# Power attention's scores over 64-row tiles, and shorter transposes in local attention, in a fused four-layer kernel

## The diff under test

- Queries of power attention: the weights now hold a zero-padded copy for each of four half-groups, so four products (q0 to q3) give tiles in which two heads' bands of a 64-row half are alternately filled and zero; ScalarE copies each result with one instruction over 128 rows. The zeroed buffer and its memsets go.
- Scores of power attention: each product contracts over 64 rows, and successive products use alternate halves of the rows.
- Local attention: the transposes of t=1, y=0 take 64 rows and give 64 columns each.
- Token shift: two products over 64 columns become one over 128.
- The stages, the steps' order and the joins of power attention are written anew.

```diff
 P_STAGES = [
-    "xT xTe g abs min exp ln hgT v",
-    "bc00 e00 s00 ab00 ... bc12 s12 q0 q1 k0 k1 qc0 qc1 lg cum hg hi he vc r1 mid mid2 kc0 lo kc1",
-    "ot1 OT0 rn0 y0 OT1 rn1 y1 x o01 pT03 s13 o02 o03 pT10 bc13 pT11 o10 ... pe12 pe13"]
+    "xT xTe g abs min exp ln hgT v q0 q1 q2 qc0 qc1 qc2 qc3 e00 e01 ab00 ab01 e02 lg cum hg he hi r1 vc mid "
+    "mid2 lo kc0 kc1 u00 m00 rm00 u01 m01 rm01 u02 m02 u03 rm02",
+    "bc00 s00 p00 pT00 pe00 o00 ... pe12 pe13 ot1 rn0 y0",
+    "OT0 OT1 rn1 y1 x o03 pT11 o10 pT12 o11 pT13 o12 o13"]
...
-P_BESIDE = {"dve": [("kc0", "mv", 4), ("rm13", "z", 4), ("pe00", "st", 3)],
+P_BESIDE = {"dve": [("kc0", "mv", 4), ("kc1", "z", 4), ("pe00", "st", 3)],
...
-        pw = dict(wqk=sb("p_wqk", [P, 2, PG, P]), wv=sb("p_wv", [P, D]), wg=sb("p_wg", [P, PH]))
+        pw = dict(wqk=sb("p_wqk", [P, 3 * PG, P]), wv=sb("p_wv", [P, D]), wg=sb("p_wg", [P, PH]))
-        p_qT = sb("p_qT", [P, 2, PH, L])
+        p_qT = sb("p_qT", [P, 2, 2 * PG, L])
...
+                n = W if t and not y else P
                 for j in range(4):
-                    mm = nc.tensor.transpose(PT_PS[:, j * P:j * P + P], f_p[:, t, j, y * P:y * P + P], ident[:])
+                    mm = nc.tensor.transpose(PT_PS[:, j * n:j * n + n], f_p[0:n, t, j, y * P:y * P + P], ident[0:n, 0:n])
...
-                nc.tensor.matmul(bank[1][:, 0:64], shift[:], zt[:, 0, 64:128], start=True, stop=True)
-                nc.tensor.matmul(bank[1][:, 64:128], shift[:], zt[:, 1, 64:128], start=True, stop=False)
-                mm = nc.tensor.matmul(bank[1][:, 64:128], carry[:], zt[:, 0, 64:128], start=False, stop=True)
+                nc.tensor.matmul(bank[1][:, 0:128], shift[:], zt[:, :, 64:128], start=True, stop=False, skip_group_check=True)
+                mm = nc.tensor.matmul(bank[1][:, 64:128], carry[:], zt[:, 0, 64:128], start=False, stop=True,
+                                      skip_group_check=True)
...
-            return 2 * (g // 2) + j % 2, 2 * (g % 2) + j // 2
+            return 2 * (g // 2) + j % 2, g % 2, slice(64 * (j // 2), 64 * (j // 2) + 64)
...
-                pe.wait_ge(*{"q0": dve_p.at(i, "vc"), "q1": act_p.at(i, "qc0"), "k0": act_p.at(i, "qc1"),
-                             "k1": dve_p.at(i, "kc0")}[s])
+                pe.wait_ge(*{"q0": dve_p.at(i, "vc"), "q1": act_p.at(i, "qc0"), "q2": act_p.at(i, "qc1"),
+                             "q3": act_p.at(i, "qc2"), "k0": act_p.at(i, "qc3"), "k1": dve_p.at(i, "kc0")}[s])
                 for g in range(2):
-                    mm = nc.tensor.matmul(bank[0][:, g * L:g * L + L], pw["wqk"][:, "qk".index(k), 2 * y + g, :], p_xT[:],
+                    mm = nc.tensor.matmul(bank[0][:, g * L:g * L + L], pw["wqk"][:, 2 * y + g + (2 * PG if k == "k" else 0), :], p_xT[:],
                                           start=True, stop=True)
...
                 for j in (0, 2, 1, 3):
-                    c, x = p_place(g, j)
-                    mm = nc.tensor.matmul(pair[1][:, j * L:j * L + n], p_qT[:, b, 4 * c + x, t * P:t * P + P],
-                                          p_kT[:, b, c, 0:n], start=True, stop=True)
+                    c, e, r = p_place(g, j)
+                    mm = nc.tensor.matmul(pair[1][:, j * L:j * L + n], p_qT[r, b, 2 * c + e, t * P:t * P + P],
+                                          p_kT[r, b, c, 0:n], start=True, stop=True)
...
-                for x in range(4):
-                    r = slice(32 * x, 32 * x + 32)
-                    op = nc.scalar.activation(p_qT[r, b].rearrange("p (g x) l -> p g x l", x=4)[:, 2 * y:2 * y + 2, x, :],
-                                              bank[0][r, :].rearrange("p (g l) -> p g l", g=2), ACT.Copy)
+                op = nc.scalar.activation(p_qT[:, b, 2 * y:2 * y + 2], bank[0][:].rearrange("p (e l) -> p e l", e=2), ACT.Copy)
...
-                    nc.gpsimd.memset(p_qT[:, int(s[2])], 0.0).then_inc(zeroed, 1)
...
     for h in range(PH):
+        c, e, r = 2 * (h // 8) + h % 2, h // 4 % 2, 2 * (h // 2 % 2) + h // 4 % 2
+        qk[:, 2 * c + e, 32 * r:32 * r + PS] = w[h * PS:(h + 1) * PS].T
+        qk[:, 2 * PG + c, 32 * r:32 * r + PS] = w[D + h * PS:D + (h + 1) * PS].T
```

More of the change, by code:

```diff
@@ L357, in build @@
         f_table = sem("f_table")
-        zeroed = sem("zeroed")
-        pw = dict(wqk=sb("p_wqk", [P, 2, PG, P]), wv=sb("p_wv", [P, D]), wg=sb("p_wg", [P, PH]))
+        pw = dict(wqk=sb("p_wqk", [P, 3 * PG, P]), wv=sb("p_wv", [P, D]), wg=sb("p_wg", [P, PH]))
         consts += [(t[:], "p_" + n) for n, t in pw.items()]
@@ L909, in f_act @@
                     op = nc.scalar.activation(f_pT0[:, g, :, P:P + W],
-                                              PT_PS.rearrange("p (c k) -> p c k", c=4)[:, :, 0:W], ACT.Copy)
+                                              PT_PS[:, 0:4 * W].rearrange("p (c k) -> p c k", c=4), ACT.Copy)
                 else:
@@ L1201, in p_act @@
                 y, = a
-                if i <= 2 and y == 0:
-                    act.wait_ge(zeroed, i)
+                if i == 1 and y == 0:
+                    act.wait_ge(*pe_f.at(2 * NSEQ, "T11"))
                 act.wait_ge(*pe_p.at(i, f"q{y}"))
                 act.wait_ge(*pe_p.at(i - 2, "s" + P_LAST))
-                for x in range(4):
-                    r = slice(32 * x, 32 * x + 32)
-                    op = nc.scalar.activation(p_qT[r, b].rearrange("p (g x) l -> p g x l", x=4)[:, 2 * y:2 * y + 2, x, :],
-                                              bank[0][r, :].rearrange("p (g l) -> p g l", g=2), ACT.Copy)
+                op = nc.scalar.activation(p_qT[:, b, 2 * y:2 * y + 2], bank[0][:].rearrange("p (e l) -> p e l", e=2), ACT.Copy)
             elif k == "e":
@@ L1466, in first @@
                     nc.gpsimd.memset(p_g3[:], 0.0).then_inc(wide_set, 1)
-                elif s == "qT0" or s == "qT1":
-                    if s == "qT1":
-                        pool.wait_ge(*pe_f.at(2 * NSEQ, "T11"))
-                    nc.gpsimd.memset(p_qT[:, int(s[2])], 0.0).then_inc(zeroed, 1)
             def step(ph, s, i):
@@ L1540, in lay_out @@
     w = a["L0_attn_b_W"]
-    qk = np.zeros((P, 2, PG, P), w.dtype)
-    for x in range(2):
-        for h in range(PH):
-            c, r = 2 * (h // 8) + h % 2, 2 * (h // 4 % 2) + h // 2 % 2
-            qk[:, x, c, 32 * r:32 * r + PS] = w[x * D + h * PS:x * D + (h + 1) * PS].T
+    qk = np.zeros((P, 3 * PG, P), w.dtype)
+    for h in range(PH):
+        c, e, r = 2 * (h // 8) + h % 2, h // 4 % 2, 2 * (h // 2 % 2) + h // 4 % 2
+        qk[:, 2 * c + e, 32 * r:32 * r + PS] = w[h * PS:(h + 1) * PS].T
+        qk[:, 2 * PG + c, 32 * r:32 * r + PS] = w[D + h * PS:D + (h + 1) * PS].T
     out["p_wqk"] = qk
```

## The computation

```python
x = x + ssm(layernorm(x)); x = x + ffn(layernorm(x))
x = x + power_attention(layernorm(x)); x = x + ffn(layernorm(x))

# power attention: 16 heads of 8
q, k, v, gate = split(x @ W.T)
log_G = cumsum(log_sigmoid(gate), axis=tokens)
S = q @ k.T                                    # per head, 256 x 256
Z = 2 * log(abs(S) + 1e-7) + log(scale) + log_G[:, None] - log_G[None, :]
P = exp(causal(Z) - rowmax(Z)); y = (P @ v) / sum(P)

# ffn, twice over: 8 heads of 64, window 64
h = shift_token(x); q, k, v = split(h @ wqkv)  # normed, rotary
o = softmax(windowed(q @ k.T)) @ v; x = x + o @ wo
h = layernorm(shift_token(x)) * g + b
a, gt = split(h @ w1 + b1); x = x + (a * gelu(gt)) @ w2 + b2
```

## Baseline

| | before |
|---|---|
| median time, us (3 runs) | 2852.81 (2852.64 to 2854.86) |
| profiled execution: time, span, us | 2858.08, 2856.3 |
| TensorE busy | 2650.9 us, 93% |
| VectorE busy | 2253.8 us, 79% |
| ScalarE busy | 2236.6 us, 78% |
| GpSimd busy | 1220.2 us, 43% |
| granted TensorE clock, mean | 0.98 |

### Its profile

The page is one execution under the profiler, slowest core; times in us unless marked ns, Lnnn a source line. Parts: engine busy times, 40 slices in busy tenths (PEclk is TensorE's granted clock), DMA queues, the critical chain, the costliest instruction groups (busy, mean ns, idle before and its releaser), DMA issues. The chain is left out here.

```text
span 2856.3 us, 55927 instructions
## 1 busy us (share of the span) xinstructions
PE 2650.9 (93%) x18868; PEld 1813.7 (63%) x18868; DVE 2253.8 (79%) x3798; ACT 2236.6 (78%) x6114; POOL 1220.2 (43%) x1089
## 2 busy tenths in 40 slices
PE   6899999789999999999899999997899999999997
PEld 3454454356666666666677777774566666666665
DVE  7999999886677677777689999996767776776774
ACT  5788888467777777777799999994677777777775
POOL 5677777664444444445300000001544444444442
PEclk8999999899999999999999999997999999999999
DMA  3000000000000000000000000000000000000000
GB/s 98 1 1 1 1 1 1 0 1 1 1 1 1 13 14 1 1 1 2 13 14 2 2 2 1 2 2 1 1 1 1 1 1 14 17 5 7 7 7 7
DMA packets 15671, 17.84 MB, mean 6 GB/s; under 512 B 3837, under 2 KB 12862, under 8 KB 15294
## 3 DMA queue, kind: packets, MB, share of 16 engines
q1 hardware_dynamic: 15390, 14.26, 1.7%
HBM read 12.16 MB, written 2.10 MB: 5 GB/s over the span
## 5 line engine op out<-in xcount | busy, mean ns | idle before, releaser
L1065 POOL TENSOR_TENSOR f_p<-f_p,f_rs 128x512 f32<-128x512 f32 (+1 forms) x256 | 321.4, 1256 | 914.2 <-DVE f_rs L1014 914.2
L902 ACT ACTIVATE f_p<-pair,f_nm 128x128 f32<-128x128 f32 (+1 forms) x1024 | 388.4, 393 | 125.6 <-DVE f_nm L1003 125.6
L1057 POOL TENSOR_TENSOR f_qb<-f_kn,f_tab 128x512 f32<-128x512 f32 x256 | 374.2, 1482 | 24.5 <-DVE f_kn L982 21.2
L679 POOL TENSOR_TENSOR m_hc<-m_h,m_c 128x512 f32<-128x512 f32 x256 | 322.1, 1279 | 109.0 <-DVE m_h L646 86.7
L646 DVE TENSOR_TENSOR_SCAN m_h<-m_a,pair 128x1024 f32<-128x1024 f32 x128 | 292.0, 2282 | 4.4
L768 PE MATMUL pair<-f_wqkv,f_hT 128*128 128x512 f32 x512 | 250.9, 614 | 17.5 <-DVE f_kn L982 13.9
L533 PE MATMUL bank<-m_hc,ident 128*128 128x512 f32 x512 | 250.5, 613 | 0.5
L816 PE MATMUL pair<-ident,f_p 128*128 128x128 f32 x1536 | 243.3, 281 | 3.7 <-DVE f_pT L1008 2.4
L608 ACT ACTIVATE m_a<-m_delta,m_A 128x255 f32<-128x255 f32 x512 | 217.6, 496 | 27.7 <-DVE m_h L646 25.3
L856 PE MATMUL bank<-f_hnT,f_w 128*128 128x256 f32 (+1 forms) x768 | 212.9, 400 | 14.1 <-DVE f_u L1040 4.6
L816 PEld LDWEIGHTS pair<-ident,f_p 128*128 128x128 f32 x1536 | 169.6, 141 | 81.9 <-issue 59.9
(11 more groups left out here) (181 smaller groups left out, 6154.6 us busy)
## 6 DMA issues: line engine op xcount, KB each, us to landing
f_wqkv<-in_f_wqkv SPq DMA_DIRECT2D x4, 768.0 KB, 4.0
out_x<-X SPq DMA_DIRECT2D x16, 128.0 KB, 1.8
f_w<-in_f_w SPq DMA_DIRECT2D x4, 341.0 KB, 3.3
f_wo<-in_f_wo SPq DMA_DIRECT2D x4, 256.0 KB, 2.7
sel<-in_sel SPq DMA_DIRECT2D x1, 768.0 KB
f_w<-in_f_w SPq DMA_DIRECT2D x4, 192.0 KB, 3.2
m_taps<-in_m_taps SPq DMA_DIRECT2D x1, 512.0 KB, 3.6
X<-in_x SPq DMA_DIRECT2D x1, 512.0 KB, 7.1
```

The lines of the kernel that those rows point to most:

```text
L679: op = nc.gpsimd.tensor_tensor(m_hc[:, g % 4, n], m_h[:, g % 2, n], m_c[:, g % 2, n].unsqueeze(1).broadcast_to([P, EC, L]), ALU.mult)
L902: op = nc.scalar.activation(f_p[:, t, j, k0:k1], SC[:, j, k0:k1], ACT.Exp, bias=f_nm[:, t, j:j + 1], accum_out=f_sm[:, t, j:j + 1])
L1057: op = nc.gpsimd.tensor_tensor(f_qb[:, t, :, o].rearrange("p (x h) d -> p x h d", x=2), f_kn[:, t, :, 32 - 32 * e:64 - 32 * e].rearrange(" ...
L1065: op = nc.gpsimd.tensor_tensor(f_p[:, t, :, k0:k1], f_p[:, t, :, k0:k1], f_rs[:, t, :].unsqueeze(2).broadcast_to([P, 4, k1 - k0]), ALU.mult)
```

## Measured

Change in run time: -1.4%.

| | before | after |
|---|---|---|
| median time, us | 2853.84 (2852.64 to 2858.80, 4 runs) | 2815.54 (2811.83 to 2821.10, 4 runs) |
| profiled span, us | 2856.3 | 2814.3 |
| ratio | | 0.9864 (95%: 0.9852 to 0.9877) |

What follows compares the result with a forecast made beforehand. Power attention was taken as bound by TensorE and ScalarE at once, the feed-forward block by TensorE alone. Savings of 26 us, 3 us for joins and 22 us for feed-forward summed to 51 us, giving 2802 us, range 2775 to 2830.

Steps and rivals of the forecast that it cites:

- 26 us in its steady state: Power attention once its pipeline is full: 1.6 us less a sequence over 16 sequences, 26 us.
- 3 in its joins: Power attention's joins, with the queries made a stage earlier: put at 3 us saved.
- the feed-forward block (22 us): Feed-forward block, bound by TensorE alone: about 0.35 us saved for each of 64 sequences and layers, 22 us.
- 1.13 us for a group of 256 columns: Power attention's scores: four products over 64 rows in alternate halves, scaled from 0.85 us at 192 columns, instead of 1.82.
- where I had 4: Power attention's score groups on TensorE: about 0.7 us saved per second-query-tile group, 0.3 per first, 4 us a sequence.
- The sum for TensorE: TensorE in power attention: 4 us saved on scores, 1.8 us spent on four added query products, net 2.2 us a sequence.
- The reason that I gave: Power attention's score products: neighbours in different halves of the rows run side by side, so a group costs less.
- 1.6 instead of 2.2: Power attention's gain a sequence: binding engines fall to near 31 us, VectorE's 30.4 stands just below, so 1.6 us counted.
- the way to slower: Power attention: close engine loads and four query round trips through one PSUM bank stall, 1.5 us more a sequence; slower 0.06.
- where I had put 0.35: Feed-forward block: eight transposes of half width save an estimated 0.35 us a sequence and layer.
- where I had put 0.15: Feed-forward block: the merged token shift saves 0.15 us a sequence and layer.
- as I had assumed: Feed-forward block: about 0.35 of the 0.5 us saved survives the wait for the normalized tile.

## Review

### Why the prediction was right

I forecast 2802 us, 51 us less, from power attention (26 us in its steady state and 3 in its joins) and the feed-forward block (22 us), and gave 2775 to 2830 as the range. It came to 2815.5 us, in the range, 38 us less. What each engine has to do was judged rightly in the main; what the lists do and what the clock does at the end were not in the sum.

**Main cause.** Power attention became 1.56 us a sequence faster, 33.67 to 32.11, and with its joins gave 27.6 of the 42 us between the two profiled spans; the feed-forward block gave 18.5; 4.2 us were given back at the end. Busy time over 370 us of power attention, before and after:

```profile
1500.00:1870.00 370.00, 359.64 (x3388) 286.52 (x3388) 337.02 (x639) 363.41 (x925) 27.02 (x44) 1.00 0.01 2
```

```profile
1500.00:1870.00 370.00, 357.14 (x3676) 265.57 (x3676) 351.63 (x663) 349.25 (x923) 25.47 (x44) 1.00 0.01 2
```

Power attention was bound by TensorE and ScalarE together, and both were relieved: TensorE's busy time fell from 32.7 to 31.0 us a sequence, ScalarE's from 33.1 to 30.3. That TensorE's relief is needed is shown by taking it back: with the score products over 128 rows again a sequence took 34.49 us with TensorE busy 99%. With each query copy split in two it took 34.86 us; there ScalarE's old load came back, but ScalarE was busy only 95%, and TensorE waited 2.2 us a sequence for the longer copies. So the cheaper copies are needed too, by their load or by their length. And the lighter loads gave the gain only in the new lists, as told below.

**The score groups.** I scaled the feed-forward block's 64-row products to 1.13 us for a group of 256 columns; it took 1.07 where it had taken 1.82. From start to start the eight groups of a sequence save 4.3 us, where I had 4. The sum for TensorE, after 1.8 us for the added query products, was 2.2 us a sequence less; its busy time fell 1.7. The reason that I gave, that products in different halves of the rows run side by side, fits the records: they start two at a time in these groups, and one at a time in the transposes over 64 rows and the products over 16 rows that lie in one half alone. That they must be neighbours in the list doesn't hold: with the four products issued half by half the group took the same 1.07 us, in one run. In the Trainium skill, page "TensorE: Matmul & The Clock Gate", Part 3, products in different row groups run concurrently; that agrees with this trace. By the same Part of the Trainium skill products also start and end strictly in the order of issue, and then the order half by half should have cost something, which it didn't (32.15 against 32.11 us a sequence). The measurement decides on the time; whether the engine changed the order it doesn't show.

**What held the gain to 1.6 us.** I counted 1.6 instead of 2.2 since VectorE would stand just below; measured 1.56. VectorE is busy 351.6 of 370 us after, 30.5 us a sequence of 32.1, and ScalarE waits in that stretch for VectorE's product of weights and scores:

```profile
ACT p_e L1217 <- DVE p_s L1290: 12.5, 12, 1.1
```

That this wait is what keeps the pace from 31 us was not tried. TensorE is still the busiest, at 31.0 us, and the pace fell by nearly what its busy time fell, 1.56 of 1.7 us. So the number came out, but my reason for it isn't shown, and that the two agree so closely is in part luck.

**What the prediction left out: the lists.** It took the new order as a 3 us matter of joins. The runs show that the order of the steps carries the gain as much as the loads do. With the new tiles fitted into the old lists a sequence took 34.05 us, more than before the change, though no engine was busy over 93%; with the old tiles in the new lists it took 37.48 us, part of which is the clock, at its half level for 3.4 us in every sequence. The change has four round trips of query product, copy and next product through one PSUM bank instead of two. In the old lists ScalarE waited 2.7 us a sequence for these products and VectorE 1.4 us for the products of the keys behind them; in the new lists ScalarE's wait is 0.4 us. I had named that stall as the way to slower; it is real, and the new lists avoid it. One way to fit the steps into the old lists was tried, so another might do better.

**The feed-forward block.** The term was 22 us, the traces show 18.5, and the block's changes alone, in the kernel before, 17.0 with 13 us of the time. Its parts were mis-sized both ways, as two timelines show, before and then after:

```profile
708.53 0.33 PE L844 MATMUL bank<-f_z,shift 128*128 128x64 f32 x2
709.14 0.38 PE L798 MATMUL pair<-band,identb 128*128 128x256 bf16 x2
...
711.54 0.63 PE L816 MATMUL pair<-ident,f_p 128*128 128x128 f32 x4
712.95 0.33 PE L850 MATMUL bank<-ident,f_hn 128*128 128x128 f32 x1 [0.79 <-DVE f_hn L1034]
...
724.13 0.66 PE L816 MATMUL pair<-ident,f_p 128*128 128x128 f32 x4
724.62 0.38 PE L757 MATMUL bank<-ident,Z 128*128 128x128 f32 x2
```

```profile
705.88 0.38 PE L844 MATMUL bank<-f_z,shift 128*128 128x128 f32 x2
706.26 0.38 PE L797 MATMUL pair<-band,identb 128*128 128x256 bf16 x2
...
708.67 0.46 PE L816 MATMUL pair<-ident,f_p 64*128 64x64 f32 x4
710.07 0.33 PE L850 MATMUL bank<-ident,f_hn 128*128 128x128 f32 x1 [0.94 <-DVE f_hn L1034]
...
721.25 0.46 PE L816 MATMUL pair<-ident,f_p 64*128 64x64 f32 x4
721.64 0.44 PE L756 MATMUL bank<-ident,Z 128*128 128x128 f32 x2
```

Four transposes of half the rows and columns take 0.39 us (721.25 to 721.64) instead of 0.49 (724.13 to 724.62): halving both saves a fifth, 0.2 us for the two groups of a sequence where I had put 0.35. The merged token shift saves 0.23 us where I had put 0.15 (0.61 us for three products, 708.53 to 709.14; 0.38 for two, 705.88 to 706.26). One of the two transpose groups stands ahead of the wait for the normalized tile, and that wait grew by 0.15 us, 0.79 to 0.94, as I had assumed. What is left is 0.28 us, and 64 times that is 18 us.

**The end.** The sum had no term for the clock. After the block's last input copy TensorE has less and less to do, and the granted clock falls from 1.00 to 0.50 (2.4 to 1.2 GHz). Busy time and clock of that last stretch: the kernel before; the feed-forward changes alone; the query copies in two; the changed kernel.

```profile
2782.60:2856.30 73.70, 57.19 (x417) 40.71 (x414) 31.42 (x69) 40.57 (x120) 18.14 (x15) 0.91 0.03 8
```

```profile
2764.10:2839.00 74.90, 58.13 (x410) 41.07 (x408) 31.36 (x69) 40.30 (x119) 18.09 (x15) 0.86 0.03 8
```

```profile
2783.10:2860.40 77.30, 60.46 (x410) 43.30 (x408) 31.41 (x69) 40.38 (x120) 18.12 (x15) 0.83 0.03 8
```

```profile
2736.40:2814.30 77.90, 61.08 (x410) 43.72 (x408) 31.42 (x69) 40.36 (x120) 18.12 (x15) 0.81 0.03 8
```

The last three run the same instructions there, and take 75 to 77.9 us as the mean clock goes from 0.86 to 0.81. So the changed kernel gave back 4.2 us at its end, and the feed-forward changes alone 1.3 us of their 17. The rest of the way from 17 us in the traces to 13 in the median times lies within the interval of that run, 8.6 to 17.7 us. This is read from the traces side by side; no run changed the clock alone, and why it falls earlier in one kernel than in another stays open.

### What to carry to other kernels

Where two engines bind a stage together, look for a change that relieves both: with either relief taken back here, a sequence took 34.5 or 34.9 us instead of 32.1, longer than before the change. What such a change pays also depends on the order of the steps. With fixed lists, an added round trip through a shared buffer has to be placed anew on every engine that takes part: the same work took 32.1 or 34.1 us a sequence by the lists alone, so time a change of tiles with lists fitted to it before judging it. A float32 product that contracts over 64 rows or fewer is worth laying out in the two halves of the rows, even for a zero-padded operand and some added products: four of 256 columns took 1.07 us instead of 1.82.

### What the hardware showed that I had not expected

- The order in which products of the two row halves are issued made no difference to the time: 1.07 us for four in either order, records starting in pairs 0.21 us apart. Four transposes over the rows of one half start one at a time, 0.06 to 0.11 us apart.
- Four transposes of 64 by 64 took 0.39 us, four of 128 by 128 took 0.49: a quarter of the elements for four fifths of the time.
- A ScalarE copy of 512 elements a row took 589 ns over 32 rows, 589 over 64 and 584 over 128.
- The last 75 us of the same instructions lasted up to 3 us longer where the granted clock fell earlier (75.0 us at a mean of 0.86, 77.9 us at 0.81).
